# Self-attention with value products of two steps in one run, four banks of transposed scores, and masked queries placed by DMA

## The chip, the cores and the metric

The kernel runs on the 8 cores of one Trainium2 chip (two dies of four cores). Each core computes its own 256 rows of the output; nothing is exchanged between cores. The metric is the device time of the slowest core in microseconds (us); smaller is better. The engines of a core are TensorE (PE in the rows; PEld is its weight load), VectorE (DVE), ScalarE (ACT), GpSimd (POOL) and SyncE (SP), whose queue issues most DMAs.

## The reference, cut to what matters

Two transformer blocks over x of shape (2, 1024, 256), with 64 context tokens and a condition vector per batch; 16 heads of width 16, all in float32:

```python
# block 0: cross-attention from all 1024 tokens to the context
x1 = x + mha(ada_ln(x), ada_ln(ctx)) @ Wp + bp
# block 1: self-attention, cross-attention, feed-forward
h  = ada_ln(x1)                                  # ln1
q, k, v = h @ qw + qb, h @ kw + kb, h @ vw + vb  # 16 heads of 16
s  = einsum('bqhd,bkhd->bhqk', q, k) / sqrt(16)
a  = einsum('bhqk,bkhd->bqhd', softmax(s), v)
x2 = x1 + a @ ow + ob
x3 = x2 + mha_cross(x2, ctx)                     # ca_qw, ca_kw, ...
y  = x3 + gelu(ada_ln(x3) @ w1 + b1) @ w2 + b2
```

A core needs keys and values of all 1024 tokens of its batch, but queries, and all that comes behind self-attention, only for its own 256 rows. So block 0 is computed for all 1024 tokens on each core.

## The kernel before

It is written engine by engine, with each engine's order by hand and semaphores between them. One PSUM tensor `ps` has 8 banks of 512 columns. Tokens stand in two halves (`c` 0 and 1) of 512; a core's own rows are the first 256 of half 0.

**Splitting into high and low parts.** Keys and queries are kept as a rounded float32r part and the rest (`qkT[:, 0]` and `[:, 1]`, `qoT[:, 0]` and `[:, 1]`). The heads are in 4 groups of 4. For a group the operands are stacked by parts on 96 partitions: `ka` holds keys (high, low, high), placed there by 48 DMAs over SP's queue in block 0 and self-attention together (`stack`, L288); `qm` holds queries (high, high, low), masked so that one head of each pair remains (`even_mask`), written by ScalarE (`move_queries`, L1314) and VectorE (`other_queries`, L1112), an instruction for each group, part and mask. Partition 96 of `qm` gets the negated row maxima, partition 96 of `ka` ones.

**Self-attention.** A *score* (`sa_scores`, L698, bank ring `J_BANKS` of three) is a 128 x 512 matmul, of which VectorE takes the row maxima (`sa_maximum`, L1140). Sixteen scores make a group: 8 units for each half of the tokens. The maxima of a group are joined, turned on TensorE (`sa_turn_maxima`, L705), copied by VectorE (L1153) and laid into `qm` by one small DMA (L313). Then *transposed scores* (`sa_weights`, L712, banks `T_BANKS`), which contain the maxima already, are put through the exponential by ScalarE (L1414) into a ring of four probability slots, and *value products* (`sa_attend`, L722) multiply them with the values. These are 128 x 32 weights in four column tiles, the four heads side by side, with ones in a further column for the sums. A step is one group and 128 keys: 2 transposed scores and 4 value products (8 records in the trace). There are 4 x 8 = 32 steps. While step t runs, two scores of a later group are issued too (`step_units`); 24 scores (`EARLY`) come ahead of the loop, 40 in steps 0 to 19.

**Order of TensorE in a step.** Transposed scores of the step, two scores, at `kb == 5` the maxima turned for the next group, at `kb == 7` the output of the group before turned, then the value products of the step two before (`LAG`).

**Ahead of the loop.** Block 0's last projections, the turn of the normalised rows, projections of queries, keys and values, the second block's modulation (`modulation_rows(3)`, `modulation(3)`), and the context's keys and values for the later cross-attention (`context_keys(1)`, L461, and `context_values(1)`, L468). Where TensorE waits for VectorE, it does filler matmuls (`keep_clock`, L566). GpSimd adds the value bias and spreads the context's keys and values, and then issues the DMAs of the feed-forward weights (L424, L425, 1 MB each) once the first row of maxima has landed.

## Time and profile before

| What | Value |
|---|---|
| Time, median of 3 runs | 193.91 us (193.61 to 193.97) |
| The profiled execution | 193.35 us; span of its slowest core (core 0) 191.6 us |
| Spans of the 8 cores | 187.8 to 191.6 us |
| Granted clock of TensorE | 1.000 on core 0, 0.973 to 1.000 on the others |
| TensorE busy | 177.9 us (93%) |
| VectorE busy | 114.3 us (60%) |
| ScalarE busy | 96.1 us (50%) |
| GpSimd busy | 41.3 us (22%) |

The span is from the first to the last instruction of the core; the device time is somewhat longer. Busy times are sums of instruction durations. They overlap between engines, and a busy TensorE is not one at its peak.

### The profile page before, as it was taken

To read this page: it belongs to the slowest core of one execution; us is meant where nothing else is said; L and a number is where in the kernel's file an instruction comes from. 1 tells how busy PE (TensorE), PEld (TensorE's weight loads), DVE (VectorE), ACT (ScalarE), POOL (GpSimd) and SP (SyncE) were. 2 spreads that over 40 slices of the span, in tenths; PEclk is the share of its full clock that TensorE was granted. 3 is DMA by queue.
4 is the path that set the end of the run, shared out by engine and by line. 5 is a ranking of instruction groups with operands and counts; after the bars stand their busy time and mean duration, and the time that the engine had idled before them with its cause. 6 is when DMAs were issued, how large, how long until landed. Compare 5 with 4: busy or idle time off the path is not lost.

```text
span 191.6 us, 3114 instructions; the slowest of 8 cores (187.8 to 191.6 us)
## 1 busy us (share of the span) xinstructions
PE 177.9 (93%) x1187; PEld 114.6 (60%) x1187; DVE 114.3 (60%) x263; ACT 96.1 (50%) x192; POOL 41.3 (22%) x53
## 2 busy tenths in 40 slices
PE   6639879999899999989989999999999999999994
PEld 2225448577587597656846454545444478857994
DVE  2243797544423847989899877878610126295591
ACT  3203369252353431743584899666779623441730
POOL 2120096900000201049822000000300092005000
DMA  3999947898000000151835940000000000000001
GB/s 43 193 310 308 277 146 180 214 311 213 21 0 3 0 2 0 31 137 38 204 86 110 338 160 0 0 4 0 0 4 0 2 5 0 0 0 3 0 0 55
DMA packets 7646, 16.28 MB, mean 85 GB/s; under 512 B 1392, under 2 KB 3024, under 8 KB 7120
## 3 DMA queue, kind: packets, MB, share of 16 engines
q1 hardware_dynamic: 7344, 13.99, 27.5%
q0 software_dynamic: 288, 2.10, 3.5%
q8 instruction: 9, 0.15, 0.4%
q14 instruction: 5, 0.04, 0.1%
HBM read 9.48 MB, written 0.26 MB: 51 GB/s over the span
## 4 chain that ended last, share of the span: by engine, by line
PE 81%; DVE 8%; DMA 5%; issue 2%; ACT 1%; SPq 1%; DVEq 0%
PE ps L712 11%; PE ps L722 9%; PE ps L698 8%; PE ps L481 6%; PE ps L493 6%; DMA w_ada<-in_w_ada 5%; PE ps L920 4%; PE ps L558 4%; PE ps L549 4%; PE ps L566 4%; PE ps L930 3%; PE ps L475 2%; PE ps L539 2%; PE ps L522 2%; DVE w_q L1212 2%; PE ps L510 2%
## 5 line engine op out<-in xcount | busy, mean ns | idle before, releaser
L1140 DVE TENSOR_REDUCE negmax_half<-ps 128x1 f32<-128x512 f32 x64 | 40.6, 683 | 7.7 <-PE ps L698 7.5
L1414 ACT ACTIVATE probs<-ps 128x512 f32<-128x512 f32 x64 | 34.6, 598 | 13.1 <-PE ps L712 12.4
L698 PE MATMUL ps<-ka,qm 96*128 96x512 f32 x64 | 22.8, 424 | 0.8 <-issue 0.8
L712 PE MATMUL ps<-qm,ka 97*128 97x512 f32 x64 | 23.3, 445 | 0.0
L722 PE MATMUL ps<-probs,w_ada 128*32 128x256 f32 x256 | 20.0, 390 | 0.0
L327 POOL TENSOR_TENSOR rstd<-spread,minus_half 128x4 f32<-128x4 f32 (+1 forms) x6 | 5.2, 867 | 58.3 <-DVE spread L973 43.4
L712 PEld LDWEIGHTS ps<-qm,ka 97*128 97x128 f32 x64 | 9.8, 188 | 12.5 <-ACT probs L1414 11.1
L698 PEld LDWEIGHTS ps<-ka,qm 96*128 96x128 f32 x64 | 12.0, 189 | 6.4 <-DVE negmax_half L1140 2.6
L1281 ACT ACTIVATE probs<-ps 128x512 f32<-128x512 f32 x16 | 8.5, 599 | 13.2 <-PE ps L514 13.2
L991 DVE TENSOR_REDUCE negmax<-ps 128x16 f32<-128x1024 f32 x8 | 9.7, 1224 | 6.4 <-PE ps L493 6.1
L493 PE MATMUL ps<-kbd,qkT 128*128 128x512 f32 x48 | 12.1, 397 | 1.4 <-DVE qkT L983 1.4
L566 PE MATMUL ps<-ka,pick 96*128 96x512 f32 x37 | 12.6, 420 | 0.0
L1271 ACT ACTIVATE qkT<-ps,vec 128x512 fp32r<-128x512 f32 x8 | 5.5, 687 | 13.1 <-PE ps L481 13.1
L493 PEld LDWEIGHTS ps<-kbd,qkT 128*128 128x128 f32 x48 | 8.7, 188 | 4.4 <-issue 2.7
L722 PEld LDWEIGHTS ps<-probs,w_ada 128*32 128x32 f32 x256 | 5.1, 108 | 10.3 <-issue 7.1
L1314 ACT ACTIVATE qm<-qoT,consts 32x512 fp32r<-32x512 f32 x16 | 10.9, 712 | 0.2
L1159 DVE RECIPROCAL rec_g<-ps 128x8 f32<-128x8 f32 x4 | 0.8, 205 | 14.9 <-PE ps L731 14.9
L1265 ACT ACTIVATE xT<-ps,ada_b,ada_a 128x512 f32<-128x512 f32 x8 | 5.9, 771 | 6.6 <-PE ps L475 6.6
L573 PE MATMUL ps<-xT 128*128 128x512 f32 x8 | 7.8, 1101 | 1.4 <-DVE xT L1049 1.4
L429 POOL CAST qkT<-xh 128x2048 fp32r<-128x2048 f32 x1 | 1.9, 1891 | 32.3 <-PE ps L698 32.3
L341 POOL TENSOR_TENSOR x_tok<-x_tok,bc 128x512 f32<-128x512 f32 (+1 forms) x5 | 8.5, 1703 | 0.5 <-DVE w_kv L1234 0.5
L558 PE MATMUL ps<-w_sa,xT 128*128 128x256 f32 x32 | 8.2, 382 | 0.0
(168 smaller groups left out, 319.4 us busy)
## 6 DMA issues: line engine op xcount, KB each, us to landing
ka<-qkT SPq DMA_DIRECT2D x48, 128.0 KB, 2.4
w_ada<-in_w_ada SPq DMA_DIRECT2D x4, 512.0 KB, 9.8
x_tok<-in_x SPq DMA_DIRECT2D x2, 512.0 KB, 9.0
w_sa<-in_w_sa SPq DMA_DIRECT2D x1, 1024.0 KB, 16.2
w_ca<-in_w_ca SPq DMA_DIRECT2D x1, 1024.0 KB, 7.1
xT<-in_w POOLq DMA_DIRECT2D x1, 1024.0 KB, 7.8
xh<-in_w POOLq DMA_DIRECT2D x1, 1024.0 KB, 11.1
bc<-in_bc SPq DMA_DIRECT2D x1, 768.0 KB, 15.2
```

Source lines behind the costliest of these rows:

```text
L341: nc.gpsimd.tensor_tensor(rows, rows, bc[:, BROAD.index(name)].unsqueeze(1).to_broadcast([P, n, D]), ALU.add).then_inc(done, 1)
L481: last = nc.tensor.matmul(bank(c, 2 + o), w[:, d, o * P:(o + 1) * P], xT[:, d, c * CH:(c + 1) * CH], start=(d == 0), stop=(d == DB - 1))
L493: last = nc.tensor.matmul(bank(c, i % 2 * 2 + d), qkT[:, l, d, at:at + P], kbd[:, 0, r, d, :], start=(k == 0), stop=(k == len(PRODUCTS) - 1))
L558: last = nc.tensor.matmul(ps[:, SA_VALUE_BANKS[c][i // 2], i % 2 * D:(i % 2 + 1) * D], xT[:, d, at:at + P], w_sa[:, 2, d, :], start=(d == ...
L566: nc.tensor.matmul(ps[:, k, :], pick[0:MAX_ROW, 0, :], ka[0:MAX_ROW, 0, 0:CH], start=True, stop=True)
L698: nc.tensor.matmul(job_bank(("scores", u)), qm[0:MAX_ROW, g, hp, s, i * P:(i + 1) * P], ka[0:MAX_ROW, 2 * g + s, h * CH:(h + 1) * CH], sta ...
L712: nc.tensor.matmul(ps[:, T_BANKS[u % len(T_BANKS)], :].rearrange("p (e n) -> p e n", e=2), ka[0:MAX_ROW + 1, 2 * g + s, kb * P:(kb + 1) * ...
L722: last = nc.tensor.matmul(ps[32 * j:32 * j + 32, PV_BANKS[g % 2], 0:OWN], v_grp[:, kb, g * HG + j, :], sa_probs[:, step % 4, j, :], start= ...
L991: nc.vector.tensor_reduce(negmax[:, c, i, :], ps[:, k:k + 2, :].rearrange("p d (h k) -> p (d h) k", k=LK), AX.X, ALU.max, negate=True).the ...
L1140: nc.vector.tensor_reduce(negmax_half[:, h, g, n:n + 1], job_bank(("scores", u)), AX.X, ALU.max, negate=True).then_inc(sa_job_taken, 1)
L1314: move = nc.scalar.activation(qm[r * PAIR:(r + 1) * PAIR, g, hp], qoT[at, MET[r]].bitcast(F32), ACT.Copy, scale=even_mask[at, hp:hp + 1])
L1414: nc.scalar.activation(to, ps[:, T_BANKS[u % len(T_BANKS)], :], ACT.Exp, scale=SCALE).then_inc(sa_exp_done, 1)
```

## The change

- Value products are issued for two steps together (`ATTENDED = 2`), behind every odd step from step 3 on, ahead of what is turned at that place. The last two steps follow behind the loop as before.
- The transposed scores get four banks (4 to 7). The value products get one bank (0) for all groups, so ScalarE takes a group's output ahead of the exponentials of step 2 of the next group.
- The queries are masked at full width into `q_masked` (in the space of the probabilities), the high part by ScalarE, the low part by VectorE, two instructions each, and twelve DMAs on SP's queue place them in `qm`, between those of the keys.
- `context_values(1)` and `context_keys(1)` move on TensorE from ahead of the projections to the stretch of the last scores ahead of the loop, in other banks. VectorE and ScalarE take them later, and the loop waits for both. The wait for the modulation moves behind the first three scores.
- GpSimd adds the value bias before it spreads the context. The maxima's DMAs share two semaphores. The projection of the second block's first half moves from step 30 to behind the loop.

```diff
-J_BANKS, T_BANKS, PV_BANKS = (2, 3, 1), (4, 5, 6), (0, 7)
+J_BANKS, T_BANKS, PV_BANK = (2, 3, 1), (4, 5, 6, 7), 0
+ATTENDED = 2
+        q_masked = probs[:, 0:NP // 2].rearrange("p a n -> p (a n)").rearrange("p (l e s n) -> p l e s n", l=2, e=2, s=DB)
-        SS_BANK = {ADA_KV: 4, ADA_Q: 3, ADA_1: 4, ADA_2: 1}
-        CTX_BANK, CTX_KEY_BANK, CTX_VALUE_BANK = 5, (6, 1), (7, 3)
+        SS_BANK = {ADA_KV: 4, ADA_Q: 3, ADA_1: 4, ADA_2: 7}
+        CTX_BANK, CTX_KEY_BANK, CTX_VALUE_BANK = 5, (6, 6), (7, 4)
...
# SP
+            def queries(g):
+                for part in range(2):
+                    sp.wait_ge(q_masks[part], 2)
+                    for r, l in enumerate(MET):
+                        if l == part:
+                            sp.dma_start(qm[r * PAIR:(r + 1) * PAIR, g].bitcast(F32),
+                                         q_masked[g * PAIR:(g + 1) * PAIR, part]).then_inc(qm_in[g], 16)
+
+            queries(0)
             stack(0, range(2), k_high, k_low)
+            queries(1)
             stack(1, range(2), k_high, k_low)
+            for g in range(2, NG):
+                queries(g)
...
# TensorE
             pe.wait_ge(own_in, 16 * 2)
-            context_values(1)
...
             modulation_turn(3)
-            context_keys(1)
...
             pe.wait_ge(k_low[0], DB)
-            pe.wait_ge(ada_ready, 4)
-            pe.wait_ge(ktx_step, 4)
             u = 0
             for _ in range(EARLIEST):
                 sa_scores(u)
                 u += 1
+            pe.wait_ge(ada_ready, 4)
             project(w_sa[:, 1], 1, 1, k_full[1])
...
+            pe.wait_ge(k_low[1], DB)
+            context_keys(1)
             while u <= FIRST:
                 sa_scores(u)
-                keep_clock(1, PV_BANKS[1])
+                keep_clock(1, T_BANKS[3])
                 u += 1
             sa_turn_maxima(0)
+            pe.wait_ge(v_taken[0], 2)
+            context_values(1)
             for u in range(FIRST + 1, EARLY):
                 sa_scores(u)
-                keep_clock(1, PV_BANKS[1])
-            keep_clock(1, PV_BANKS[1])
-            pe.wait_ge(k_low[1], DB)
+                if u > FIRST + 3:
+                    keep_clock(1, T_BANKS[3])
+            keep_clock(1, T_BANKS[3])
+            pe.wait_ge(ktx_step, 4)
+            pe.wait_ge(vtx_step, 2)
...
                     for u in step_units(step):
                         sa_scores(u)
+                    if step == LAG + 1:
+                        pe.wait_ge(v_ready, TB)
+                    if step > LAG and step % ATTENDED == ATTENDED - 1:
+                        for earlier in range(step - LAG - 1, step - LAG - 1 + ATTENDED):
+                            sa_attend(earlier)
...
-                    for i in range(OB):
-                        if step == EARLY_TURN + 4 + 2 * i:
-                            pe.wait_ge((aT_ready, sa_pv_taken)[i], (1, NG - 1)[i])
-                            project_attention(0, i)
-                    if step == LAG:
-                        for c in range(NC):
-                            pe.wait_ge(v_ready[c], QB)
-                    if step >= LAG:
-                        sa_attend(step - LAG)
+                    if step == EARLY_TURN + 4:
+                        pe.wait_ge(aT_ready, 1)
+                        project_attention(0, 0)
...
             for i in range(OB):
+                if i == 1:
+                    project_attention(0, i)
                 pe.wait_ge(aT_ready, i + 2)
                 project_attention(1, i).then_inc(so_full, 1)
...
# VectorE: other_queries and its calls leave; context_values(1) moves behind maximum 23
+            dve.wait_ge(sq_low, DB)
+            for hp in range(2):
+                nc.vector.tensor_scalar(q_masked[:, 1, hp], qoT[:, 1].bitcast(F32), even_mask[:, hp:hp + 1], None,
+                                        ALU.mult).then_inc(q_masks[1], 1)
...
# ScalarE: move_queries and its calls leave
+            act.wait_ge(sq_high, DB)
+            for hp in range(2):
+                nc.scalar.activation(q_masked[:, 0, hp], qoT[:, 0].bitcast(F32), ACT.Copy,
+                                     scale=even_mask[:, hp:hp + 1]).then_inc(q_masks[0], 1)
...
+            for g in range(NG):
+                act.wait_ge(qm_in[g], 16 * len(MET))
             for g in range(NG):
                 for kb in range(TB):
                     step = g * TB + kb
+                    if kb == LAG and g > 0:
+                        sa_take_out(g - 1)
```

## Rows read from the trace of the kernel before

**Rows 1.** The page's totals: busy us (share of the span) xinstructions

```profile
PE 177.9 (93%) x1187; PEld 114.6 (60%) x1187; DVE 114.3 (60%) x263; ACT 96.1 (50%) x192; POOL 41.3 (22%) x53
```

**Rows 2.** Busy time by stretch: us, each engine (xinstructions), granted clock, DMA share, GB/s

```profile
85.50:102.50 17.00, 16.30 (x64) 11.12 (x65) 15.26 (x27) 8.28 (x13) 11.30 (x15) 1.00 0.45 103
102.50:136.00 33.50, 33.50 (x231) 16.82 (x230) 27.19 (x50) 25.91 (x48) 1.23 (x3) 1.00 0.27 82
136.00:153.40 17.40, 17.40 (x152) 7.69 (x149) 2.92 (x9) 13.61 (x27) 1.53 (x1) 1.00 0.01 2
```

**Rows 3.** The chain that ended last, inside the loop: start us, us, what

```profile
102.97 0.46 PE ps L712 x2
...
119.86 0.57 PE ps L722 x8
120.43 0.67 PE ps L712 x2
121.10 0.47 PE ps L698 x2
...
151.92 1.43 PE ps L722 x24
```

**Rows 4.** Timeline of one step: start, us, engine, instructions [idle before <-releaser]

```profile
119.22 0.63 PE L698 MATMUL ps<-ka,qm 96*128 96x512 f32 x2
119.25 1.09 ACT L1414 ACTIVATE probs<-ps 128x512 f32<-128x512 f32 x2 [0.17 <-PE ps L712]
119.66 1.29 DVE L1140 TENSOR_REDUCE negmax_half<-ps 128x1 f32<-128x512 f32 x2 [0.42 <-PE ps L698]
```

**Rows 5.** The chain that ended last, ahead of the loop and behind it

```profile
68.25 0.86 PE ps L468 x4
...
156.09 0.92 PE ps L737 x4
```

**Rows 6.** Timeline from the last projections of block 0 to the first scores

```profile
68.36 0.69 DVE L1004 TENSOR_TENSOR outT<-outT,ps 128x512 f32<-128x512 f32 x1 [0.21 <-PE ps L539]
69.83 3.62 PE L549 MATMUL ps<-w_p,outT 128*128 128x256 f32 x16
...
80.28 3.55 DVE L1112 TENSOR_SCALAR qm<-qoT,consts 32x512 fp32r<-32x512 f32 x8
80.71 1.32 ACT L1314 ACTIVATE qm<-qoT,consts 32x512 fp32r<-32x512 f32 x2
...
85.49 0.93 PE L698 MATMUL ps<-ka,qm 96*128 96x512 f32 x3 [0.77 <-issue]
```

**Rows 7.** The keys' DMAs (L288) on SP's queue: ns min/median/max, then landing

```profile
L288 SPq DMA_DIRECT2D ka<-qkT x48: 585/597/1572, 25.4 to 103.6; - x48
...
DMA to landing us min/median/max: 2.3/2.4/10.5
```

**Rows 8.** Timeline of the last maxima ahead of the loop, to step 4

```profile
99.47 7.31 DVE L1140 TENSOR_REDUCE negmax_half<-ps 128x1 f32<-128x512 f32 x12
99.57 0.77 SPq L313 DMA_DIRECT2D qm<-maxT_g  x1
...
102.06 0.78 POOL L424 DMA_DIRECT2D xT<-in_w  x1 [4.66 <-DMA qm<-maxT_g]
...
102.81 0.62 PE L712 MATMUL ps<-qm,ka 97*128 97x512 f32 x2
...
108.34 0.72 PE L712 MATMUL ps<-qm,ka 97*128 97x512 f32 x2
```

**Rows 9.** Timeline around the maxima turned in step 21, for group 3

```profile
137.80 0.27 PE L705 MATMUL ps<-consts,negmax_g 128*8 128x128 f32 x1
...
138.42 0.62 SPq L313 DMA_DIRECT2D qm<-maxT_g  x1
```

**Rows 10.** Timeline of POOL: the spreading of the context values

```profile
88.36 1.19 POOL L404 TENSOR_SCALAR vbd<-vtx,consts 128x128 f32<-128x128 f32 x2
```

**Rows 11.** The keys' DMAs (L288) issued between 102 and 104 us, their landing

```profile
DMA to landing us min/median/max: 2.3/8.6/10.5
```

More of the change, by code:

```diff
@@ L254, in job_bank @@
             return ps[:, J_BANKS[JOB[job] % len(J_BANKS)], :]
-        SO_BANKS = (J_BANKS[JOB["out", 1] % len(J_BANKS)], PV_BANKS[0])
+        SO_BANKS = (J_BANKS[JOB["out", 1] % len(J_BANKS)], T_BANKS[3])
         OWN_PV_BANKS, OWN_SUM_BANKS = (2, 0), (3, 1)
@@ L395, in _, with bias_values @@
             nc.gpsimd.memset(v_grp[:, QB:TB, :, DH:DH + 1], 1.0).then_inc(fills_made, 1)
-            pool.wait_ge(qm_others, OTHERS_BY_DVE)
+            def bias_values(c):
+                bias = bc[:, BROAD.index("L1_xcond_sa_vb")].rearrange("p (h n) -> p h n", h=H)
+                for i in range(QB):
+                    pool.wait_ge(v_taken[c], i // 2 + 1)
+                    rows = v_grp[:, c * QB + i, :, 0:DH]
+                    nc.gpsimd.tensor_tensor(rows, rows, bias, ALU.add).then_inc(v_ready, 1)
+            bias_values(0)
+            bias_values(1)
             low_context(1)
@@ L409, in _ @@
             add_rows("L1_xcond_sa_ob", 0, OB, own_biased)
-            def bias_values(c):
-                bias = bc[:, BROAD.index("L1_xcond_sa_vb")].rearrange("p (h n) -> p h n", h=H)
-                for i in range(QB):
-                    pool.wait_ge(v_taken[c], i // 2 + 1)
-                    rows = v_grp[:, c * QB + i, :, 0:DH]
-                    nc.gpsimd.tensor_tensor(rows, rows, bias, ALU.add).then_inc(v_ready[c], 1)
-            bias_values(0)
-            bias_values(1)
             pool.wait_ge(v_full[0], 2)
@@ L718, in sa_attend @@
                 pe.wait_ge(sa_exp_done, (step + 1) * 2)
-                if kb == 0 and g >= 2:
-                    pe.wait_ge(sa_pv_taken, g - 1)
+                if kb == 0 and g > 0:
+                    pe.wait_ge(sa_pv_taken, g)
                 for j in range(HG):
-                    last = nc.tensor.matmul(ps[32 * j:32 * j + 32, PV_BANKS[g % 2], 0:OWN],
+                    last = nc.tensor.matmul(ps[32 * j:32 * j + 32, PV_BANK, 0:OWN],
                                             v_grp[:, kb, g * HG + j, :], sa_probs[:, step % 4, j, :],
@@ L779, in _ @@
             for g in range(NG):
-                pe.wait_ge(sa_max_in[g], 16)
+                pe.wait_ge(sa_max_in[g % 2], 16 * (g // 2 + 1))
                 for kb in range(TB):
@@ L1105, in _ @@
             normalise(1)
-            context_values(1)
-            def other_queries(g):
-                for r in range(1, len(MET)):
-                    for hp in range(2):
-                        at = slice(g * PAIR, (g + 1) * PAIR)
-                        last = nc.vector.tensor_scalar(qm[r * PAIR:(r + 1) * PAIR, g, hp],
-                                                       qoT[at, MET[r]].bitcast(F32), even_mask[at, hp:hp + 1], None, ALU.mult)
-                last.then_inc(qm_others, 1)
             for k in range(2):
@@ L1151, in sa_take_maxima @@
                 if g >= 2:
-                    dve.wait_ge(sa_max_in[g - 2], 16)
+                    dve.wait_ge(sa_max_in[g % 2], 16 * (g // 2))
                 nc.vector.tensor_copy(maxT_g[0:UNITS, g % 2, :],
@@ L1177, in _ @@
                 sa_maximum(u)
+            context_values(1)
             for g in range(NG):
@@ L1309, in take_modulation @@
                 nc.scalar.activation(ss_sb[:, k, :], ss_rows(ADA_ORDER[k]), ACT.Copy).then_inc(ss_row_ready, 1)
-            def move_queries(g, r, hp):
-                at = slice(g * PAIR, (g + 1) * PAIR)
-                move = nc.scalar.activation(qm[r * PAIR:(r + 1) * PAIR, g, hp],
-                                            qoT[at, MET[r]].bitcast(F32), ACT.Copy, scale=even_mask[at, hp:hp + 1])
-                if r == 0 and hp == 1:
-                    move.then_inc(qm_first, 1)
-                elif r == len(MET) - 1 and hp == 1 and g >= OTHERS_BY_DVE:
-                    move.then_inc(qm_others, 1)
-            def first_queries(g):
-                for hp in range(2):
-                    move_queries(g, 0, hp)
-            def other_queries(g):
-                for r in range(1, len(MET)):
-                    for hp in range(2):
-                        move_queries(g, r, hp)
             act.wait_ge(vec_in, 16)
@@ L1390, in _ @@
                     take_values(c, k)
-                    if c == 0 and k == 1:
-                        first_queries(1)
-            first_queries(2)
-            act.wait_ge(qm_others, OTHERS_BY_DVE)
-            other_queries(2)
+            context_keys(1)
             def sa_take_out(g):
@@ L1415, in _ @@
                                              scale=SCALE).then_inc(sa_exp_done, 1)
-                    if kb == 3 and g > 0:
-                        sa_take_out(g - 1)
-                    if MOVE_STEP <= step < MOVE_STEP + 2 * len(MET):
-                        move_queries(NG - 1, *divmod(step - MOVE_STEP, 2))
                     if step == EARLY_TURN + 1:
```

26 lines of the change are left out of this document (6 added, 20 removed).

## The prediction, made before the changed kernel was run

> **What bounds the kernel now.** I read the totals first, then the stretches, then the chain. TensorE is busy for 93% of the span, VectorE for 60%, ScalarE for 50% [rows 1]. The average hides two stages inside self-attention. In the loop of 32 steps (102.5 to 153.4 us) TensorE has no idle at all, while VectorE is busy for 27.2 of the first 33.5 us and ScalarE for 13.6 of the last 17.4. In the stretch ahead of it (85.5 to 102.5) VectorE carries 15.3 of 17.0 [rows 2]. So the loop is TensorE's own time, and its head is VectorE's row of maxima.
>
> The chain of waits shows what a step costs TensorE [rows 3]: the value products of a step (8 records) 0.57, two transposed scores 0.67, two scores 0.47, sum 1.71 us. Steps without scores (from step 20) are 0.57 + 0.67 = 1.24. Two rows say that part of this belongs to the change from one kind to the other. Transposed scores that follow no value products take 0.46 and not 0.67. The last three steps' value products, 24 records in a row, take 1.43 and not 1.71: the second and third cost 0.43 each. So a run of value products, however long, carries 0.14 of its own and 0.21 in what follows it, together about 0.34.
>
> **Part 1, value products in pairs.** Before there are 30 runs (behind steps 2 to 31, three steps' in the last); after there are 15 (behind the odd steps from 3, four steps' in the last). A run saved is worth 0.34 where TensorE sets the time.
> - Steps 4 to 19: 16 runs become 8, -2.7 us. A pair of steps is then 0.67 + 0.47 + 0.46 + 0.47 + 0.57 + 0.43 = 3.07, before 3.42. VectorE does two maxima in 1.29 and idled 0.42 a step; ScalarE does two exponentials in 1.09 [rows 4]. That is 2.6 and 2.2 of 3.07, so both follow. Three score banks: the fourth score of a pair needs the first one reduced. The first is readable 0.44 after its start [rows 4], reduced 0.68 later, 1.12 behind its start; the fourth starts 1.16 behind it. That fits with 0.04 to spare and stays a rival.
> - Steps 20 to 31: 12 runs become 6, -2.0 us. A pair is 2.13 (before 2.48). ScalarE's two exponentials in 1.09, of 0.60 each, stand 0.49 apart: 1.96 a pair and 0.1 for taking the output, so it just keeps up. It does so because of the fourth bank: with three, the last transposed scores of a pair would wait for the exponential of its first, up to 0.4 a pair. In steps 0 to 19 I cost that bank at nothing, since TensorE paces the exponentials there.
> - One value bank: a group's last products are in the run behind step 1 of the next group, ScalarE takes them ahead of step 2's exponentials (0.39), and the bank is written again behind step 3, over 1.5 us later. Nothing on the path.
> - The projection of the second block's first half leaves step 30: -0.4 in the loop. It comes back behind the loop, ahead of the second residual sum. Two such products take 0.92 there now [rows 5], so 0.4 to 0.5; a filler matmul and the first block's work lie behind it. I take +0.3; bounds 0 and 0.5.
>
> **Part 2, the head of the loop.** The context values (L468, 0.86 [rows 5]) leave their place ahead of the row turn. The vector work that they partly covered ends at 69.05 and the out projection starts at 69.83 [rows 6], so that starts 0.8 earlier and all behind it shifts. VectorE loses eight masks, 3.55 us in a row, and gets two of the same column count, 0.9. ScalarE gets two, priced by the row of two on 32 partitions at 1.32 [rows 6]; they fit the gap ahead of its second key copy. The wait for the second modulation, late today behind VectorE's 3.55, moves behind three scores, and the context keys (about 0.85) leave. The first scores, now at 85.49 [rows 6], could start 2.15 earlier, at 83.3.
>
> The queries now go through SP's queue: twelve DMAs of 128 KB, three of them ahead of the first keys and three ahead of the second half's. One takes 0.60 of SP and lands 2.4 after its issue [rows 7]. VectorE's masks should be ready at about 79.1, SP issues the third query DMA to 79.7, the keys of group 0 from 79.7 to 81.5, the last landing at 83.3: no later than TensorE. The second half's keys are issued when their low parts exist, 2.15 earlier too, and by then (85.1) the queue is free. The last six query DMAs and the keys of group 2 are out at about 97.6, when the first row of maxima (99.57 now [rows 8], 97.4 then) wants the queue. Priced from both sides the queue costs 0 to 0.6 us; I take 0, since VectorE is behind by more.
>
> Most of the lead of 2.15 us is given back. VectorE reduces unbroken, 12 maxima in 7.31 us, 0.6 apart [rows 8]. The context keys enter ahead of score 13: about 1.0 us of TensorE against 0.7 of work that the full banks still hold for VectorE, +0.3. The context values stand between the turned maxima and score 17, where VectorE has nothing left: +0.8 (bounds 0 and 0.9). And the loop may no longer start while VectorE still reduces. Now transposed scores start at 102.81, though maximum 23, the seventh of the row from 99.47, ends at 103.76 [rows 8]. After the change they write the bank of the context values and wait until VectorE has taken those, behind maximum 23: 103.76 - 1.05 + 0.4 = 103.1. Steps 0 to 3 are then VectorE's again (eight maxima from 104.0), behind them one run, and step 4 starts at 108.5; now it starts at 108.34 [rows 8]. Head: +0.2 us (bounds -2.1, all of the lead kept, and +1).
>
> **Part 3, the row of maxima for the next group.** It is turned at step 5 and needed at step 8. From the turn to SP's issue 0.62 [rows 9], from the issue to landed 2.49 (99.57 to POOL's 102.06 [rows 8]): 3.1. For groups 1 and 2 TensorE has 0.24 + 3.07 = 3.3 us of work, so nothing. For group 3 (no scores left) it has 0.24 + 2.13 and about 0.2 for a turned output, 2.6: a stall of 0.5. For group 1 there is a second trouble. The feed-forward weights, 2 MB on POOL's queue, go out behind the context work, which now comes behind the value biases and ends in the context values: 103.1, then 1.19 for those [rows 10] and 1.3 for a bias row, so they are issued at 105.6 and not at 102.06. They fill the DMA engines for some 8 us; the row of group 1 is issued at 112.3, into their end. The keys' DMAs that ran beside them landed after 8.6 (median) to 10.5 us [rows 11]. I take +0.4 for step 8; bounds 0 and 8.
>
> The rule on this: the Trainium skill, DMA: Bandwidth & Descriptors, section Queues, rings and completion order, says that each DMA engine takes turns between the queues that have work, switching from packet to packet. By it a row of 4 KB passes after about one packet of the weights, and +0.4 would be near 0; by the landings of the 128 KB transfers beside that load it would be up to 8. No row of this trace shows a small transfer under the load.
>
> **Sum.** +0.2 - 2.7 + 0.4 - 2.0 - 0.4 + 0.5 + 0.3 = -3.8 us with unrounded terms. The profiled execution took 193.35 (span 191.6 and 1.75 around it), giving 189.55. The median of the runs shown is 193.91, 0.56 more; from it I forecast 190.1.
>
> **Rivals.**
> - A, as above: 190.1, own range 189.0 to 191.1. Chance 0.57.
> - B, the lead is kept: the context work hides where filler matmuls stand today. The head is then -1.0 (the wait for the bank remains) to -2.1: 187.8 to 188.9. Against it: VectorE's row is unbroken, it has no backlog at the turn. 0.14.
> - C, the row of group 1 waits for the weights to drain, a stall of 1.5 to 2.5 at step 8: 191.2 to 192.2. 0.14.
> - D, that row takes the 8.6 to 10.5 us of the large transfers, a stall of 6 to 8: 195.7 to 197.7, slower. It decides from a landing 6.9 us after the issue (2.5 + 0.2 + 4.2). Against it: it has 4 KB, and the load should end at 114. 0.04.
> - E, the score banks: the fourth score of a pair waits for the second reduction, 0.6 a pair, eight pairs, +4.8: 194.9, slower. It decides from 0.5 a pair. For it, only 0.04 to spare; against it, the rows of one step repeat to 0.02. 0.06.
> - F, pairing saves nothing, because 0.14 and 0.21 belong to each step and not to each run: head, projection and tail are left, 193.9 to 194.1. The row of 24 records speaks against it. 0.05.
>
> About 0.2% (0.4 us) is what a measurement of this kernel tells from no change. A, B and C are faster (0.85), F is the same (0.05), D and E slower (0.10). Leaving out B's far end, D, E and F gives 187.8 to 192.2.
>
> **What would show it.** Value products in pieces of 16 records, 1.00 us each; pairs of steps at 3.07 with scores and 2.13 without; the first score at 83.3; the first transposed scores at 103.1, with TensorE idle ahead of them until VectorE's context values; step 4 at 108.5; a stall of 0.5 ahead of step 24 that ends on the DMA of the maxima; no wait for exponentials in the last 12 steps. I am wrong if pairs with scores take over 3.3 us, if the loop starts after 104, or if step 8 waits over 1 us for its row.

## The result: 1% faster, half of what was forecast

| | Median | Lowest and highest | Against the kernel before, on the same chip |
|---|---|---|---|
| Kernel before | 193.76 us | 193.43 to 193.97 | |
| Changed kernel | 191.81 us | 191.40 to 194.62 | 0.9904 [0.9881, 0.9926] |
| Changed kernel, a second time | 192.10 us | 191.25 to 192.57 | 0.9896 [0.9871, 0.9920] |

The change gives 1.9 us (1.4 to 2.3 by the interval); I had forecast 3.8. The range held the time, near its upper end. A few executions of each kernel run some per cent longer on some of the cores, the profiled one of the changed kernel (194.62 us) among them; the ratios leave them out, and a second profile of the changed kernel (191.25 us) stands beside the first where that matters.

The totals of the changed kernel, and the granted clock in 40 slices, which answer to [rows 1]:

```profile
PE 175.5 (91%) x1184; PEld 117.1 (61%) x1184; DVE 110.3 (57%) x257; ACT 85.7 (44%) x178; POOL 40.8 (21%) x53
PEclk9999999999999999999999998799999999999999
PE 77%; DVE 10%; DMA 8%; issue 2%; ACT 1%; SPq 1%; DVEq 0%
```

TensorE has 2.4 us less to do, ScalarE 10.4. New are a dent in the clock in the 25th and 26th slices, inside the loop, and 1.21 us of "issue" and 5.09 us of DMA on the chain there. The chain of the slowest core, core 2, answers to [rows 3]:

```profile
101.86 0.46 PE ps L576 x2
102.32 1.21 issue
103.53 0.70 PE ps L718 x2
...
112.88 5.09 DMA qm<-maxT_g
118.01 0.73 PE ps L718 x2
...
120.73 1.87 PE ps L728 x16
...
125.85 0.67 PE ps L718 x2
126.51 0.47 PE ps L704 x2
126.98 0.47 PE ps L718 x2
127.45 0.58 PE ps L704 x2
128.03 1.00 PE ps L728 x16
```

It shows three things. The last five rows are an undisturbed pair of steps: 0.67 + 0.47 + 0.47 + 0.58 + 1.00 = 3.19 us, forecast 3.07. At 102.32 TensorE stands still for 1.21 us ahead of the loop. At 112.88 the row of maxima of group 1 is issued, and it takes 5.09 us until it lets step 8 go. Soon behind, the same 16 value products take 1.87 instead of 1.00.

The windows of that core say why (us of the window, then busy time of PE, PEld, DVE, ACT, POOL with counts, granted clock, DMA share, GB/s):

```profile
102.00:106.00 4.00, 2.79 (x12) 1.89 (x11) 2.93 (x6) 1.89 (x4) 2.47 (x4) 1.00 0.58 136
...
114.00:118.00 4.00, 1.52 (x18) 0.60 (x17) 1.75 (x3) 0.93 (x2) 0.00 (x0) 1.00 0.42 169
118.00:123.00 5.00, 4.99 (x26) 2.68 (x27) 2.57 (x4) 2.41 (x5) 0.00 (x0) 0.66 0.00 0
```

From 114 to 118 TensorE is busy for 1.52 of 4.00 us, then the granted clock is 0.66 over 5 us: 3.4 of them, from 119.3, at half, the lower level of 1.2 GHz. In the loop of the kernel before, no core has such a stretch; here cores 2 and 7 have it behind step 8's wait, and cores 5 and 6 around the loop's start, behind the 1.2 us of idle. The second profile has it at the loop's start alone, on cores 4, 6 and 7.

Core 2's timeline around the two places answers to [rows 8]:

```profile
98.82 4.27 DVE L1141 TENSOR_REDUCE negmax_half<-ps 128x1 f32<-128x512 f32 x7 [0.75 <-PE ps L704]
...
103.02 0.41 DVE L1057 TENSOR_TENSOR vtx<-ps,bc 128x256 f32<-128x256 f32 x1
...
103.53 0.70 PE L718 MATMUL ps<-qm,ka 97*128 97x512 f32 x2 [1.21 <-issue]
...
106.71 0.53 POOL L435 DMA_DIRECT2D xh<-in_w  x1
...
112.88 0.70 SPq L324 DMA_DIRECT2D qm<-maxT_g  x1
...
118.01 0.73 PE L718 MATMUL ps<-qm,ka 97*128 97x512 f32 x2 [2.50 <-DMA qm<-maxT_g]
```

The idle ahead of the loop ends on VectorE's context values, taken behind the seventh maximum of its row, as forecast. VectorE itself has waited 0.75 ahead of that row, because TensorE did the context values (L478) when VectorE had nothing left.

**Where each core's time went.** The stage ahead of the first score varies from core to core, so I anchor on the end of block 0's last reciprocal (`divide`). From there to the first score it takes 19.35 us before on every core and 17.44 after (17.57 on core 4), so 1.91 less. In the second profile of the changed kernel it is 17.45 to 17.92, so on some cores up to 0.5 of this lead is missing; I have not followed that up. The rest, in us, starts of TensorE's instructions (before and after on core 0, which is undisturbed; then cores 2 and 7 of after):

| Stretch | Before | After | After, core 2 | After, core 7 |
|---|---|---|---|---|
| first score to first transposed score | 17.3 | 19.8 | 19.8 | 19.8 |
| from there to step 4 | 5.5 | 5.5 | 5.5 | 5.5 |
| step 4 to step 8 | 6.9 | 6.4 | 8.9 | 9.1 |
| step 8 to step 20 | 20.8 | 19.2 | 20.7 | 20.7 |
| step 20 to the last value product | 17.0 | 15.1 | 15.1 | 15.1 |
| from there to the last projection | 3.7 | 4.1 | 4.1 | 4.1 |
| behind that | 34.9 | 34.9 | 35.0 | 35.0 |

Undisturbed, the change is worth -1.9 + 2.5 - 2.0 - 1.9 + 0.4 = -2.9 us. The measured ratio gives -1.9, so about 1.0 is lost to something that this sum leaves out. The candidates are the wait ahead of step 8 and the clock; the missing lead of some cores is a third, which no run here isolates.

### The profile page after: what moved, and what is told of

The parts are those of the page before. It is cut to its first block, busy times and chain, and to the rows that moved or that the text cites. A ratio compares the mean times of both kernels' runs of the same rounds, so it can differ in the third digit from the quotient of the medians.

```text
span 192.8 us, 3092 instructions; the slowest of 8 cores (185.9 to 192.8 us)
## 1 busy us (share of the span) xinstructions
PE 175.5 (91%) x1184; PEld 117.1 (61%) x1184; DVE 110.3 (57%) x257; ACT 85.7 (44%) x178; POOL 40.8 (21%) x53
## 4 chain that ended last, share of the span: by engine, by line
PE 77%; DVE 10%; DMA 8%; issue 2%; ACT 1%; SPq 1%; DVEq 0%
PE ps L718 8%; PE ps L728 8%; PE ps L704 8%; PE ps L491 6%; PE ps L503 6%; DMA w_ada<-in_w_ada 5%; PE ps L932 4%; PE ps L559 4%; PE ps L568 4%; PE ps L576 3%; PE ps L942 3%; DMA qm<-maxT_g 3%; DVE negmax_half L1141 3%; PE ps L485 2%; PE ps L549 2%
## 5 line engine op out<-in xcount | busy, mean ns | idle before, releaser
L1141 DVE TENSOR_REDUCE negmax_half<-ps 128x1 f32<-128x512 f32 x64 | 40.1, 682 | 14.0 <-PE ps L704 13.6
L1396 ACT ACTIVATE probs<-ps 128x512 f32<-128x512 f32 x64 | 33.1, 603 | 20.5 <-PE ps L718 20.0
L704 PE MATMUL ps<-ka,qm 96*128 96x512 f32 x64 | 24.2, 447 | 0.7 <-issue 0.4
L718 PE MATMUL ps<-qm,ka 97*128 97x512 f32 x64 | 21.5, 426 | 3.7 <-DMA qm<-maxT_g 2.5
L728 PE MATMUL ps<-probs,w_ada 128*32 128x256 f32 x256 | 18.0, 401 | 0.0
L718 PEld LDWEIGHTS ps<-qm,ka 97*128 97x128 f32 x64 | 10.9, 190 | 9.7 <-issue 4.1
L1283 ACT ACTIVATE probs<-ps 128x512 f32<-128x512 f32 x16 | 8.5, 598 | 13.2 <-PE ps L524 13.2
L728 PEld LDWEIGHTS ps<-probs,w_ada 128*32 128x32 f32 x256 | 6.9, 112 | 7.9 <-ACT probs L1396 3.0
L576 PE MATMUL ps<-ka,pick 96*128 96x512 f32 x34 | 11.4, 422 | 0.0
L413 POOL TENSOR_TENSOR w_ada<-w_ada,bc 128x256 f32<-128x256 f32 x8 | 5.7, 729 | 10.1 <-ACT w_ada L1294 10.1
## 6 DMA issues: line engine op xcount, KB each, us to landing
xh<-in_w POOLq DMA_DIRECT2D x1, 1024.0 KB, 11.1
```

Source lines behind the costliest of these rows:

```text
L576: nc.tensor.matmul(ps[:, k, :], pick[0:MAX_ROW, 0, :], ka[0:MAX_ROW, 0, 0:CH], start=True, stop=True)
L704: nc.tensor.matmul(job_bank(("scores", u)), qm[0:MAX_ROW, g, hp, s, i * P:(i + 1) * P], ka[0:MAX_ROW, 2 * g + s, h * CH:(h + 1) * CH], sta ...
L718: nc.tensor.matmul(ps[:, T_BANKS[u % len(T_BANKS)], :].rearrange("p (e n) -> p e n", e=2), ka[0:MAX_ROW + 1, 2 * g + s, kb * P:(kb + 1) * ...
L728: last = nc.tensor.matmul(ps[32 * j:32 * j + 32, PV_BANK, 0:OWN], v_grp[:, kb, g * HG + j, :], sa_probs[:, step % 4, j, :], start=(kb == 0 ...
L1141: nc.vector.tensor_reduce(negmax_half[:, h, g, n:n + 1], job_bank(("scores", u)), AX.X, ALU.max, negate=True).then_inc(sa_job_taken, 1)
L1283: nc.scalar.activation(probs[:, p, :], ps[:, WEIGHT_BANKS[c][p], :], ACT.Exp, scale=SCALE).then_inc(exp_done[c], 1)
```

## Experiments: the two disturbances

**weights_first.** In the changed kernel GpSimd issues the feed-forward weights ahead of its context work.

```diff
             bias_values(1)
...
+            pool.wait_ge(sa_max_in[0], 16)
+            pool.dma_start(w_1, t["w_1"]).then_inc(ffn_in, 16)
+            pool.dma_start(w_2, t["w_2"]).then_inc(ffn_in, 16)
...
             low_context(1)
...
-            pool.wait_ge(sa_max_in[0], 16)
-            pool.dma_start(w_1, t["w_1"]).then_inc(ffn_in, 16)
-            pool.dma_start(w_2, t["w_2"]).then_inc(ffn_in, 16)
```

> The changed kernel, with GpSimd issuing the two feed-forward weight DMAs ahead of its context work instead of behind it (still behind the first landed row of maxima, so at about 101 us and not at 105). Theory 1 (the row of maxima of group 1, needed at step 8, queues behind the weights): the wait ahead of step 8, 0 to 2.6 us over the cores in the changed kernel, falls to under 0.5 on every core, the dip of the granted clock behind it goes, and the time falls by 1 to 2.5 us, to about 190. Theory 2 (the gain was lost in the head of the loop and at the score banks, and step 8 is only where one execution happened to wait): no change within 0.3 us of the changed kernel, 191.6 to 192.0.

191.59 us, 0.9897 [0.9872, 0.9921]. The weights go out 11.5 to 14 us ahead of the row, and step 8 waits on no core. The time stays, though: the clock still falls around the loop's start, on cores 2, 3 and 5, for 3.4, 6.8 and 3.4 us. The wait alone isn't the loss.

**weights_late_before.** The kernel before, with its weights later: the two DMAs wait for score 29 too.

```diff
             pool.wait_ge(sa_max_in[0], 16)
+            pool.wait_ge(sa_job_full, JOB["scores", EARLY + 5] + 1)
             pool.dma_start(w_1, t["w_1"]).then_inc(ffn_in, 16)
```

> The kernel before with one wait added: GpSimd issues the weight DMAs only when score 29 is done (about 106 us instead of 102). Theory 1: step 8 of the kernel before (115.2 us) now waits 0.5 to 2.5 us for its row of maxima, and the time rises by 1 to 2 us. Theory 2: nothing waits, the time stays within 0.4 us of the kernel before.

204.60 us (203.13 to 212.28), 1.0603 [1.0552, 1.0655]. I had expected 1 to 2 us; this is far more than a wait. The row follows the first weights by 5.8 us (10.5 before, 6.9 in the changed kernel), and step 8 waits 0.6 to 3.4. (Waits of step 8 are given here and below by the idle of its weight load; 0.4 of it is there without any wait of the matmul.) The other 8 to 10 us stand in the windows of core 1:

```profile
114.00:118.00 4.00, 2.00 (x13) 1.12 (x14) 1.47 (x3) 2.14 (x5) 0.00 (x0) 0.98 0.18 75
118.00:138.00 20.00, 20.00 (x78) 9.56 (x78) 8.68 (x16) 8.30 (x16) 0.00 (x0) 0.50 0.00 1
138.00:146.00 8.00, 8.00 (x60) 3.79 (x59) 6.21 (x13) 4.62 (x9) 0.62 (x1) 0.98 0.00 0
```

Behind a wait of 2.5 us the clock stands at half for 20.5 us (17.1 and 13.7 on cores 5 and 6), with TensorE busy throughout. So a wait in this loop costs its length only where the clock holds.

**How long does the row wait?** In the profiles a core's second weight transfer and step 8 lie like this (landing = issue + time to landing; us):

| Core (changed kernel) | Second weights issued | landed | Row issued | Step 8 starts |
|---|---|---|---|---|
| 1 | 106.20 | 116.0 | 112.36 | 116.26 |
| 2 | 106.71 | 117.8 | 112.88 | 118.01 |
| 3 | 105.81 | 115.0 | 111.96 | 115.24 |
| 4 | 105.34 | 115.3 | 111.49 | 115.55 |
| 5 | 105.06 | 115.5 | 112.13 | 115.68 |
| 7 | 106.21 | 117.4 | 112.36 | 117.62 |

The landings come from rows like the second one here, core 2's (KB, then us from issue to landing); the first counts the packets and MB of GpSimd's queue:

```profile
q0 software_dynamic: 288, 2.10, 3.6%
...
xh<-in_w POOLq DMA_DIRECT2D x1, 1024.0 KB, 11.1
```

Step 8 starts 0.2 to 0.3 us behind the landing of the weights on all six cores where it waits by more than 0.4. The late-weights kernel repeats it on all eight cores: 115.8 and 116.00 on core 1, 117.0 and 117.22 on core 6. In the second profile of the changed kernel cores 0, 3, 5 and 7 start step 8 between 0.2 and 1.1 us before the weights' end, so there the row did pass.

The packets in the traces show how both can be. The row is 8 packets of 512 bytes, and on quiet queues (weights_first, fillers) the first of them starts 1.33 to 1.35 us after SP's issue. On core 2 that would be at 114.2, but they start between 115.14 and 117.29, each of them within 0.02 us of the moment at which one of the 16 DMA engines has moved the last of its share of the weights. It is the same on cores 1, 4 and 7; on core 3 five packets go through at once and three behind such an end. (The trace does not name a packet's engine; I pair them by time.) So each packet waits until its engine is done with the weights, and the row lands with the slowest of its eight engines. On core 0 of the second profile the row's last packet starts at 115.06, while the weights' last one starts at 116.6: that engine, as I read it, was none of the row's eight.

The Trainium skill (DMA: Bandwidth & Descriptors, section Queues, rings and completion order) says that each DMA engine takes turns between its queues, packet by packet, and puts a packet at some 9 to 17 descriptors. The profile counts 288 pieces for the 2 MB, which is 9 for each MB on each of 16 engines. If such nine are one packet in the skill's sense, the rule lets the row in only behind an engine's whole share of 1 MB, and these traces agree with it; that they are one packet no run here shows.

**fillers.** weights_first, and five more filler matmuls ahead of the loop, in TensorE's idle.

```diff
-            keep_clock(1, T_BANKS[3])
+            keep_clock(6, T_BANKS[3])
             pe.wait_ge(ktx_step, 4)
```

> The kernel weights_first with five more filler matmuls (5 x 0.23 us) ahead of the wait for VectorE in front of the loop, where TensorE is idle for 1.2 us. Theory 1 (this idle lets the granted clock fall to half right at the start of the loop, in 3 of 8 cores of weights_first, 1.0 us from there to step 4, twice that once): no fall of the clock between 95 and 110 us on any core, every core 5.5 us from the first transposed scores to step 4, the time 0.3 to 1 us less than weights_first. Theory 2 (the falls have nothing to do with the idle): as weights_first.

190.85 us, 0.9841 [0.9818, 0.9864]: -3.1 us. No core has a low clock in the loop, none waits at step 8. That is about the undisturbed sum of the table (-2.9). Against weights_first, which differs in the fillers alone, it is 1.1 us less (0.9841 against 0.9897, intervals apart): that is what the clock costs when there is no wait. All profiles together say the same. In six of them TensorE stands still for 1.2 us ahead of the loop (the changed kernel twice, weights_first, three_banks, pairs_undone, score_behind), and on 21 of these 48 cores the clock falls around the loop's start; in the eight profiles without that idle it falls there on none of 64.

**fillers_late** has the same fillers with the weights where the change put them.

> The changed kernel with only the five fillers ahead of the loop; the feed-forward weights go out behind the context work as in the changed kernel. Theory 1 (row of maxima behind the weights): step 8 waits 0 to 3 us as in the changed kernel, and the slowest core is still the one that waits, so 191 to 192, clearly above the 190.85 of fillers with early weights. Theory 2 (only the idle ahead of the loop costs): the same as fillers, 190.9.

0.9870 [0.9842, 0.9898]: -2.5 us. This ratio rests on three of six executions (191.33, 191.51 and 192.32 us); the others took 195.59, 196.19 and 211.60, so the median of all is 193.95. In the two at 195.59 and 196.19 one or two cores are 2.6 to 3.9 us longer than all others, at a mean clock of 0.956 to 0.965. That would fit a fall behind the wait, but neither has a profile. In the profiled one step 8 waits 0.4 to 2.1 us, and the clock stays up in the loop on all cores, behind the longest wait too. Against fillers that is 0.6 us for the wait when the clock holds, though the two intervals overlap. So of the 1.0 to 1.2 us lost in the executions that the ratios hold, the clock at the loop's start is the larger part. In the others the wait can have cost more.

**changed_again** is the changed kernel in the same call, for its spread.

> The changed kernel once more, on the chip of the next two, to compare with. If both waits count (step 8 for its row of maxima, and the falls of the clock they and the idle ahead of the loop bring), its single times should scatter more than those of the kernel before: 191 to 193.5.

192.10 us, 0.9896. In its profile step 8 waits 0.9 on one core and at most 0.4 on the others; the three cores whose clock falls at the loop's start take 6.6 us from there to step 4 instead of 5.5. One of them, core 7, is its slowest (189.5), but core 0, whose clock holds, is only 0.2 us behind it. So the long waits of the first profile belong to that execution. The clock's 1.0 us is on some cores of both, and how much of it the slowest core pays differs by execution. Core 6 of the first profile, at the loop's start:

```profile
101.00:107.00 6.00, 5.27 (x16) 4.07 (x16) 4.25 (x8) 3.67 (x7) 3.71 (x5) 0.72 0.52 129
```

## Experiments: the head

**head.** Instead of filling the idle, take its cause away. TensorE does the context values behind score 15 in a filler's place, while VectorE still has full banks; VectorE takes them right behind the turned maxima; the fillers behind all scores are back, the weights go first.

```diff
+            pe.wait_ge(v_taken[0], 2)
             while u <= FIRST:
                 sa_scores(u)
-                keep_clock(1, T_BANKS[3])
+                if u == FIRST - 1:
+                    context_values(1)
+                else:
+                    keep_clock(1, T_BANKS[3])
                 u += 1
             sa_turn_maxima(0)
-            pe.wait_ge(v_taken[0], 2)
-            context_values(1)
             for u in range(FIRST + 1, EARLY):
                 sa_scores(u)
-                if u > FIRST + 3:
-                    keep_clock(1, T_BANKS[3])
+                keep_clock(1, T_BANKS[3])
...
# VectorE
             sa_take_maxima(0)
+            context_values(1)
             for u in range(FIRST + 1, EARLY):
                 sa_maximum(u)
-            context_values(1)
```

> The kernel weights_first with TensorE's context values put in the place of one filler ahead of the turned maxima, fillers again behind every score, and VectorE taking the context values right behind the first row of maxima instead of behind maximum 23. If the context values between the turn and score 17 cost 0.8 us of VectorE and the wait behind maximum 23 another 0.4 to 1.2: the first transposed scores come 1.2 to 2 us earlier after the first score (19.8 us now, 18 then), without idle ahead of them and without a fall of the clock; time 189.5 to 190.5. If the head is bound by VectorE's maxima alone: less than 0.4 us.

189.36 us (189.03 to 189.62), 0.9768 [0.9747, 0.9790]: 4.5 us faster than before, the best version. Core 7's timeline:

```profile
96.56 1.03 PE L479 MATMUL ps<-w_ca,ctxT 128*128 128x256 f32 x4
...
98.67 0.40 DVE L1059 TENSOR_TENSOR vtx<-ps,bc 128x256 f32<-128x256 f32 x1
...
99.00 7.29 DVE L1143 TENSOR_REDUCE negmax_half<-ps 128x1 f32<-128x512 f32 x12
...
101.85 0.62 PE L577 MATMUL ps<-ka,pick 96*128 96x512 f32 x2
102.31 0.62 PE L719 MATMUL ps<-qm,ka 97*128 97x512 f32 x2
```

The transposed scores (L719) follow the fillers with nothing between, and VectorE's twelve maxima are one row again. From the first score to the loop it takes 17.9 us, 19.8 in the changed kernel and 17.3 before: a head of -1.9 + 0.6 = -1.3, inside rival B's -1.0 to -2.1. The lead could be kept, but not by the order the change gave it.

**head_late** is the same with the weights where the change put them.

> The kernel head, but with the feed-forward weights behind the context work as in the changed kernel. GpSimd gets the context values about 4 us earlier there, so the weights can go out at about 101 to 102 instead of 105, and the row of group 1 should find them nearly drained: step 8 waits 0 to 1 us, time 189.4 to 190.4. If it is equal to head (189.4), the order on GpSimd no longer matters once the context values come early: the lateness of the weights in the changed kernel was itself a result of where the context values were put.

189.75 us, 0.9776 [0.9749, 0.9802]. The row follows the weights by 8.3 us (9.7 in head); step 8 waits 0.7 to 1.9 us on three cores. The medians are 0.4 apart and the intervals overlap, so with the clock up, the place of the weights is worth at most a few tenths.

## Experiments: pairs and banks

**pairs_only.** The pairing alone, in the kernel before.

```diff
-                    if step == LAG:
+                    if step == LAG + 1:
                         for c in range(NC):
                             pe.wait_ge(v_ready[c], QB)
-                    if step >= LAG:
+                    if step > LAG and step % 2:
+                        sa_attend(step - LAG - 1)
                         sa_attend(step - LAG)
```

> The kernel before with only the pairing of value products: three banks of transposed scores, two value banks, queries and context work as before. If a run of value products carries 0.34 us wherever it stands: steps 4 to 19 save 2.7 us. If a pair saves only 0.23 there, as in the changed kernel (3.19 instead of 3.42, the fourth score waits about 0.11 for its bank): 1.8. In steps 20 to 31 three banks should hold it back: a pair at 2.4 to 2.5, so nothing to 0.5 us there. In all 2 to 3 us faster than the kernel before, 191 to 192: as fast as the whole change, which would mean that the rest of the change nets nothing.

193.32 us, 0.9994 [0.9977, 1.0010]: nothing, where I had expected 2 to 3 us. Its chain on core 3 at a step where maxima are turned:

```profile
121.09 1.00 PE ps L722 x16
122.09 0.66 PE ps L712 x2
122.75 0.25 PE ps L698
...
123.02 1.29 DVE negmax_half L1141 x2
...
124.52 0.27 PE ps L705
124.79 1.00 PE ps L722 x16
```

The run takes 1.00 here as well, but the old order turns the maxima ahead of it. TensorE then waits for VectorE's last two maxima and the join, from 123.0 to 124.5, with the 1.00 us of products that would cover it standing behind the wait. Steps 20 to 24 take 5.7 us (5.3 before) with three banks, and steps 24 to 31 8.8 (9.7).

**pairs_ahead** is pairs_only with the run ahead of what is turned.

> The kernel before with pairs alone (pairs_only, no gain), but with the run of value products ahead of the turned maxima and the turned output in its step, as the change has it, instead of behind them. If pairs alone gained nothing because TensorE stood at the turned maxima for VectorE's join and at the turned output, with the run waiting behind them: steps 8 to 19 take 19.2 to 19.6 us instead of 20.5, and the time falls by 1.0 to 1.3 against pairs_only, to 0.994 of the kernel before. Steps 4 to 7 stay at 6.9, because there ScalarE still moves queries between the exponentials. If the three banks or the moves are all of it: no change.

192.69 us, 0.9966 [0.9946, 0.9987]: -0.7 us. Steps 8 to 20 come down from 20.6 to between 19.6 and 19.8, against 19.2 in the changed kernel. From step 20 to the last value product it takes 17.4, more than before (17.0) and as much as in three_banks below: what is missing there is the fourth bank. The 0.5 that is left in steps 8 to 20 isn't that bank's, as three_banks has 19.2 there; its cause is open.

**three_banks.** The changed kernel with three banks of transposed scores.

```diff
-J_BANKS, T_BANKS, PV_BANK = (2, 3, 1), (4, 5, 6, 7), 0
+J_BANKS, T_BANKS, PV_BANK = (2, 3, 1), (4, 5, 6), 0
...
```

> The changed kernel with three banks of transposed scores instead of four. Theory A (the fourth bank is what lets pairs pay, in every step): as in the kernel before with pairs alone, a pair takes about 3.42 us instead of 3.19 in steps 4 to 19 and 2.4 instead of 2.14 in steps 20 to 31, so 3 to 4 us slower than the changed kernel, about 195. Theory B (my forecast: the fourth bank counts only from step 20 on): steps 8 to 19 stay at 19.2 us, only the last 12 steps lose 1.5 us.

194.20 us, 1.0029 [1.0007, 1.0051]: 2.4 us above the changed kernel. Steps 4 to 8 and 8 to 20 are the same as with four (6.4 and 19.2); 20 to 24 take 5.6 instead of 4.5, 24 to 31 8.7 instead of 8.0, and 31 to the last product 3.2 instead of 2.6. Over six pairs that is 0.4 each, the upper end of what was forecast. The chain of core 7 shows the exponential that the last transposed scores of a pair wait for:

```profile
138.44 0.61 ACT probs L1396
...
139.09 0.50 PE ps L718
139.59 1.00 PE ps L728 x16
```

**pairs_undone.** The changed kernel with a run for each step.

```diff
...
-                    if step > LAG and step % ATTENDED == ATTENDED - 1:
-                        for earlier in range(step - LAG - 1, step - LAG - 1 + ATTENDED):
-                            sa_attend(earlier)
+                    if step >= LAG:
+                        sa_attend(step - LAG)
```

> The changed kernel with a run of value products behind each step from step 2 on. With 0.23 us a pair lost in steps 4 to 19 and 0.34 in steps 20 to 31: 1.8 + 2.0, less what step 8 then waits less (0 to 2.5), so 2 to 4 us slower than the changed kernel, 194 to 196, slower than the kernel before by up to 2. If pairing were worth nothing: 191.8.

1.0111 [1.0061, 1.0162], 2.1 us slower than before and 4.0 slower than with the pairs. That rests on three executions of seven (194.81, 195.33 and 197.11 us); the other four took 200.79 to 201.45, and in them one or two cores are 5.0 to 6.5 us longer than all others, at a mean clock of 0.940 to 0.966. From the first transposed scores to the last value product core 4, whose clock holds, takes 50.2 us, core 0 of the changed kernel 46.3: 3.9 us for the pairs. So without the pairs the change's other parts lose: the head gives back more than the first score gains, the tail is longer, and the clock falls here too, on four cores at the loop's start.

**score_behind.** weights_first with the last score of a pair behind the run, so that it needn't wait for its bank.

```diff
-                    for u in step_units(step):
+                    units = step_units(step)
+                    behind = units[1:] if step > LAG and step % ATTENDED == ATTENDED - 1 else []
+                    for u in units[:len(units) - len(behind)]:
                         sa_scores(u)
...
+                    for u in behind:
+                        sa_scores(u)
```

> The kernel weights_first with the last score of each pair of steps moved behind the run of value products. If the 0.11 us between scores and run (0.58 instead of 0.47) is the wait of the fourth score for its bank: a pair takes 3.07 instead of 3.19, steps 8 to 19 take 18.6 instead of 19.3, 1.0 us in all. If it is the cost of the change from whole matmuls to column tiles, or the score behind the run only moves it: 0, or 0.1 a pair more, since VectorE gets its fourth score 1 us later.

193.98 us, 0.9957 [0.9923, 0.9992]; weights_first is at 0.9897. The 0.11 a pair isn't to be had this way: steps 8 to 20 take 19.1 us instead of 19.2, but 4 to 8 take 6.5 instead of 6.4 and 20 to 24 4.8 instead of 4.5. In its profile the clock falls at the loop's start on 5 of 8 cores, for up to 10.2 us. Whether that is this order's doing or the execution's can't be told from one profile, so the run settles the gain in the loop and not the loss of the whole. It does settle one rival: with nothing to wait for, the run of products starts 0.33 us behind the score ahead of it, as it did before, so the extra 0.11 in the changed kernel isn't a price of going over to column tiles.

## Why the prediction had the direction and half the size

The miss is 1.9 us. The measured 191.8 lies outside A's own range (189.0 to 191.1) and inside C's (191.2 to 192.2), but C's wait isn't what put it there: weights_first takes that wait away and stays at 191.6. The full range held because it reached up to C's end. (Its lower end, 187.8, is B's far end, which the prediction says it leaves out.) By the stretches, 1.3 of it is in sizes of steps that I had (-2.9 undisturbed, where my sum without step 8's +0.4 is -4.2), and 0.6 is disturbance (1.0 measured, 0.4 forecast).

**What held.** The chain of reasoning from the rows stood in most steps. Pairs of steps without scores: 2.13 us forecast, 1.13 + 1.00 measured. The saving sat in the run (16 products in 1.00 against 2 x 0.57) and in the transposed scores behind it, so rival F falls. The fourth bank counts from step 20 and not ahead of it. The loop starts 19.8 us behind the first score, which is the forecast distance to the tenth (83.3 to 103.1), and TensorE idles there until VectorE's context values. Steps 20 to the last product: -1.9 forecast, -1.9 measured, though by another road. The stall of 0.5 at step 24 for the row of group 3 isn't there. Another of nearly its size is, as core 0's chain shows:

```profile
134.16 0.94 PE ps L718 x4
135.10 1.00 PE ps L728 x16
136.10 0.38 PE ps L737 x2
...
136.51 0.22 DVE rec_g L1160
...
136.75 0.37 DVE w_q L1163 x2
...
137.16 0.44 PE ps L810 x2
```

The row, issued at 134.51, had landed when step 24's first transposed scores started at 136.29, 1.8 us later; I had priced it by one that took 2.5 beside key transfers [rows 8]. In its place, what is turned costs more behind a run of 16: the turned outputs 0.38 (0.22 before, twice), the turn of the finished rows (L810) 0.44 (0.22 before), and ahead of that some 0.2 of waiting for two VectorE operations, which now follow the output's turn too closely. Some 0.7 in all.

**Where sizes were off in the steps I had.**

- *Head, +0.2: measured +0.6.* The first score comes 1.91 earlier, not 2.15; steps 0 to 3 take 5.5, not 5.4. What I called a loss of +0.3 and +0.8 and a wait (2.5 in all) was sized right.
- *Steps 4 to 19, -2.7: measured -2.0.* This is the largest miss in a term, and the step of it that failed is "That fits with 0.04 to spare". A pair takes 3.19, not 3.07, since the fourth score starts late by 0.11 (0.58 instead of 0.47 in the chain): rival E's wait, at a fifth of its price. Core 0's timeline shows it:

```profile
123.57 0.74 PE L704 MATMUL ps<-ka,qm 96*128 96x512 f32 x2
123.82 0.19 PEld L704 LDWEIGHTS ps<-ka,qm 96*128 96x128 f32 x1 [0.29 <-DVE negmax_half L1141]
```

  The second weight load starts 0.25 behind the first matmul and waits 0.29 for VectorE. I had compared the end of the reduction with the matmul's start, but in the kernel the wait for the bank (`next_job`) stands ahead of the weight load too, and the load comes some 0.2 ahead of the matmul: the bank was wanted some 0.2 before it was free. Eight pairs of 0.11 are 0.9 us; 0.7 shows in the stretch.
- *Tail, +0.3: measured +0.4.*

Head 0.4, pairs 0.7 and tail 0.1 are 1.2 of the 1.3.

**Step 8, "I take +0.4; bounds 0 and 8".** Fillers against fillers_late puts it at 0.6, so the number was near and its grounds were not; that is luck. I let the load last "some 8 us" and end at 114. From the first issue to the second landing it lasts 11.9 us on core 0 before (102.06; 102.84 + 11.1), and after the change 9.1 to 12.0 by core, 11.8 on core 2. I also took a packet of the weights for small when I wrote that by the rule of turns +0.4 would be near 0: the row's packets wait for all that their engine still has of the second MB. That is rival C's mechanism, with waits from 0 to 3.1 us where C said 1.5 to 2.5. By the prediction's own sign ("if step 8 waits over 1 us for its row") it was wrong here in the first profile, where the matmul waits 1.3 to 2.6 us on four cores, and not in the second, where it waits 0.4 at most. In an execution of the usual length most cores escape the wait, because the row's eight engines are done with the weights about when the row comes out.

**What wasn't in it at all: the granted clock.** I costed idle time of TensorE at its own length. The idle ahead of the loop is followed, on two or three of eight cores, by 3.4 us at 1.2 GHz: +0.9 to +1.1 us in steps 0 to 3. The rows I had read show a clock of 1.00 in all windows of the loop [rows 2], in an order in which TensorE never idled there; I carried that clock over to an order with an idle stretch ahead of it. The runs put the price at 1.1 us (fillers against weights_first). Both disturbances gone, 1.2 us come back (fillers against the changed kernel, -3.1 and -1.9).

**Open.** How often the clock falls on the slowest core can't be told from one or two profiled executions a kernel. That the idle is what lowers the clock rests on the order of events and on kernels with and without it: fillers, fillers_late, head and head_late, whose TensorE is kept at work ahead of the loop, have no fall at its start on any core. It doesn't follow each time: three to six of eight cores with the same 1.2 us keep their clock, and so do all cores of fillers_late behind waits of up to 2.1 us. What decides between the cores no run here shows.

## What to carry to other kernels

When work moves on a queue, measure again how far the bulk transfers behind it stand from the next small transfer that the path needs; here the distance shrank from 10.5 to 6.9 us and waits of up to 3.1 us appeared. Price an idle stretch of the main engine ahead of a dense loop at more than its length, and put independent work there that is already ordered (the context values behind score 15), rather than behind the last thing its consumer does. Batching pays only if what is ordered next to the batch doesn't wait: the pairs were worth 3.9 us in the changed kernel, 0.7 in the kernel before with the run moved ahead, and nothing with the run left behind what is turned.

## What the runs showed of the hardware that I had not expected

- In the late-weights kernel a wait of 2.5 us of TensorE (core 1) was followed by 20.5 us at the half clock while TensorE was busy throughout; in the changed kernel waits of 3.0 and 3.1 us were followed by 3.4 us each. The shorter wait cost six times as much low clock.
- A 4 KB transfer on SP's queue landed 1.8 us after its issue at most with the queues quiet, 2.5 beside the keys, and 5.1 at the end of 2 MB on GpSimd's queue: each of its 8 packets started within 0.02 us behind an engine's last piece of the weights.
- Eight cores that run the same program differ in all of this: in the changed kernel 0 to 3.1 us of wait at one step, and 0 to 3.4 us of low clock in the loop.
